# Covariance attention with a ring of 24 tiles: two lags in the order of loads and stores

### What does this kernel compute?

```python
# x: (16, 256, 128, 128) fp32, IC = 32
b, c, h, w = x.shape
m = h * w
xf = x.reshape(b, c, m)
g_x = einsum('ic,bcm->bim', g_w, xf) + g_b[None, :, None]
t = einsum('ic,bcm->bim', theta_w, xf) + theta_b[None, :, None]
mu = mean(t, axis=-1)
sigma = einsum('bim,bjm->bij', t, t) / m - mu[:, :, None] * mu[:, None, :]
attn = softmax(sigma / sqrt(ic), axis=-1)
y = einsum('bij,bjm->bim', attn, g_x)
w_y = einsum('ci,bim->bcm', w_w, y) + w_b[None, :, None]
return (w_y + xf).reshape(b, c, h, w)
```

### Which lines change?

`free` is the number of refills that may have been issued behind the store of u. Before, it is u + 1 (a lag of none) at the last store of each image and at u = REFILLS - 1, and u - 3 (a lag of four) otherwise. After, the lag is none at u = REFILLS - 1 alone, two at the last store of each image and at the first eight stores of the whole run (u < 8), and four otherwise.

```diff
     LOAD_LAG = 4
+    SHORT_LAG = 2
...
             for u in range(IMAGES * UNITS):
                 store(u)
-                catch_up = u % UNITS == UNITS - 1 or u == REFILLS - 1
-                free = u + 1 if catch_up else u + 1 - LOAD_LAG
+                short = u < UNITS // 2 or u % UNITS == UNITS - 1
+                lag = 0 if u == REFILLS - 1 else SHORT_LAG if short else LOAD_LAG
+                free = u + 1 - lag
                 while refilled < min(free, REFILLS):
                     refill(refilled)
                     refilled += 1
```

### What does the profiler show before the change?

One profiled execution on the slowest core, in us unless ns is written; L12 is line 12 of the kernel. 1 busy time (PEld: TensorE's weight loads), 2 busy tenths in 40 slices (PEclk: granted clock), 3 DMA queues, 4 the chain that ended last, 5 costly groups with the idle time before them and its releaser, 6 DMA issues.

```text
span 1298.8 us, 18859 instructions
## 1 busy us (share of the span) xinstructions
PE 1048.5 (81%) x7392; PEld 345.5 (27%) x7392; DVE 430.5 (33%) x483; ACT 466.4 (36%) x578; POOL 605.3 (47%) x263
## 2 busy tenths in 40 slices
PE   6797988869888796788988869788797788978885
PEld 2223232222322222232232322322223132222321
DVE  1232333423334232232333313334232342323333
ACT  1243433424334242242433424334242343424343
POOL 0263653616546263362645616456262463625547
PEclk9999999989999999798999989999898899999997
DMA  9999999999999999999999999999999999999978
GB/s 390 422 399 426 426 425 425 425 426 423 425 426 426 427 398 426 399 398 426 426 426 426 426 422 389 425 426 426 418 400 426 407 411 426 426 426 399 425 324 358
DMA packets 73996, 538.20 MB, mean 414 GB/s; under 512 B 8224, under 2 KB 8384, under 8 KB 8384
## 3 DMA queue, kind: packets, MB, share of 16 engines
q1 hardware_dynamic: 73728, 536.90, 99.4%
q10 hardware_dynamic: 192, 0.13, 0.0%
HBM read 268.57 MB, written 268.44 MB: 413 GB/s over the span
## 4 chain that ended last, share of the span: by engine, by line
issue 51%; POOL 41%; PE 4%; DVE 2%; POOLq 1%; ACT 1%; DVEq 0%; ACTq 0%
POOL ring L221 41%; PE ps_out L274 2%; DVE ring L414 2%; PE ps_t L240 1%; PE ps_s L247 1%; POOLq L220 1%; PE ps_y L257 1%; ACT t_sb L338 0%; POOLq L95 0%; DVE tT L408 0%; ACT ring L353 0%; POOL shift L214 0%; PE ps_s L287 0%; ACT y_sb L343 0%; PE ps_s L281 0%
## 5 line engine op out<-in xcount | busy, mean ns | idle before, releaser
L221 POOL TENSOR_TENSOR ring<-ring,shift 128x1024 f32<-128x1024 f32 x240 | 566.0, 2358 | 664.0 <-ACT shift L353 664.0
L274 PE MATMUL ps_out<-y_sb,v_sb 32*128 32x512 f32 x2048 | 375.5, 680 | 146.8 <-DVE ring L414 98.9
L414 DVE SCALAR_TENSOR_TENSOR ring<-ps_out,weights_sb,ring 128x1024 f32<-128x1024 f32 x256 | 325.6, 1272 | 321.6 <-PE ps_out L274 321.6
L353 ACT ACTIVATE shift<-ps_out,weights_sb 128x1024 f32<-128x1024 f32 x240 | 267.5, 1115 | 454.9 <-POOL ring L221 375.9
L240 PE MATMUL ps_t<-ring,weights_sb 128*32 128x512 f32 x2048 | 261.7, 625 | 42.2 <-DMA ring<-in_x_dram 34.3
L257 PE MATMUL ps_y<-ring,weights_sb 128*32 128x512 f32 x2048 | 285.6, 636 | 0.0
L408 DVE STREAM_TRANSPOSE tT<-t_sb 128x512 f32<-128x512 f32 x128 | 91.2, 712 | 492.1 <-ACT t_sb L338 465.8
L274 PEld LDWEIGHTS ps_out<-y_sb,v_sb 32*128 32x128 f32 x2048 | 104.4, 192 | 416.5 <-DVE ring L414 224.2
L247 PE MATMUL ps_s<-tT 128*128 128x129 f32 x1024 | 154.5, 295 | 31.0 <-DVE tT L408 31.0
L338 ACT ACTIVATE t_sb<-ps_t,weights_sb 128x512 f32<-128x512 f32 x128 | 88.0, 688 | 245.6 <-PE ps_t L240 245.6
L247 PEld LDWEIGHTS ps_s<-tT 128*128 128x128 f32 x1024 | 129.3, 198 | 144.1 <-DVE tT L408 75.7
(11 more groups left out here) (24 smaller groups left out, 46.7 us busy)
## 6 DMA issues: line engine op xcount, KB each, us to landing
ring<-in_x_dram SPq DMA_DIRECT2D x256, 1024.0 KB, 18.7
out_dram<-ring SPq DMA_DIRECT2D x256, 1024.0 KB, 16.4
weights_sb<-in_weights_dram ACTq DMA_DIRECT2D x1, 98.0 KB, 5.3
w_sb<-in_w_wT_dram ACTq DMA_DIRECT2D x1, 32.0 KB, 5.8
```

The costliest lines, as they stand in the source:

```text
L221: pool.tensor_tensor(block_x, block_x, shift_of(image, n, r), ALU.add).then_inc(shift_added, 1)
L274: mm = pe.matmul(ps_out[:, k, c, :], v_sb[rows, bass.ts(k, P)], y_sb[rows, n % 2, :], start=True, stop=True)
L353: act.activation(shift_of(image, n, r), ps_out[:, ACT_K, :, :], ACT.Identity, bias=w_bias[:, ACT_K:ACT_K + 1]).then_inc(wy_copied, 1)
L414: dve.scalar_tensor_tensor(out=block_x, in0=ps_out[:, DVE_K, :, :], scalar=w_bias[:, DVE_K:DVE_K + 1], in1=block_x, op0=ALU.add, op1=ALU.a ...
```

### How fast was the old version?

| | |
|---|---|
| time, median of 3 | 1299.4 us (1298.12 to 1300.01) |
| profiled execution: time, span | 1300.72 us, 1298.8 us |
| DMA moved | 538.20 MB, mean 414 GB/s |
| busy: PE, POOL, ACT, DVE | 1048.5, 605.3, 466.4, 430.5 us |
| a load of 1 MB, issue to landing, median | 18.7 us |
| a store of 1 MB, issue to landing, median | 16.4 us |

### What did the forecast say?

The prediction took the bandwidth of the one DMA queue as the bound. It summed 1299.4 - 1.6 (start) - 0.8 (image ends) = 1297.0 us, with a range of 1288 to 1305 us.

### Did it help?

Run time stayed within half a per cent, up by 0.38%.

The change made the kernel slower: 1303.29 us (median of 22 runs, 1301.12 to 1308.59) against 1298.94 us (median of 22 runs, 1295.64 to 1303.93). The ratio is 1.0038, with a 95% interval of 1.0030 to 1.0047, so 4 to 6 us were lost. The profiled execution after took 1302.63 us, its span is 1300.8 us.

A forecast was written before the change was run, and what follows sets the result against it.

The forecast's parts named there:

- The bound: Whole kernel: one DMA queue moves 537 MB; at 426 GB/s that is 1260 us of the 1298.8 us span.
- The stall it saw behind an image's end: Behind the gap at an image's end: 306 GB/s over 5 us, 1.4 us lost; cause left open.
- The start: First stores: a lag of two brings the first load some 6 us sooner, winning about 1.6 us.
- the thin queue: After the first loads: 309 GB/s at 73 to 76 us, 317 at 82 to 85, losing 0.82 and 0.77 us.
- The image ends: Two of five loads move behind the next image's third and fourth stores; the queue should just not run dry.
- this margin: At image ends: work until about 28 us after the last store's issue, next store 24 us after the catch-up's start.
- The small gain at the ends: All image ends: SyncE free some 10 us sooner, no block of five stores; 0.8 us won in all.
- The way to a slower end: Queue runs dry before the next image's stores, 0.6 us at each of 14 ends: 1306 us; slower given 0.22.

### Why was the prediction right and wrong?

The main cause of the measured outcome: at every third image end TensorE stands still for 5.5 to 5.9 us at the hardware loop's back edge, and the next image's first store comes 26 to 28 us after the last one. With two loads fewer behind that last store 7 to 13 of the 16 DMA engines run out of work before it comes, where at most one did, and the transfers behind it land late. With the lag of two at these four ends alone the kernel took 1304.16 us against 1297.82 us (ratio 1.0057); with the loop unrolled no engine ran out there and the same lag cost nothing that could be told from noise (ratios 1.0014 without it, 1.0015 with it).

**The bound.** The prediction said that the bandwidth of the one queue bounds the kernel, and that only time below 426 GB/s can be won or lost. That fits: the windows with a loss or a gain are windows of the DMA queue, and no engine has other work than before. What was missing is whose time counts. It treated the queue as one server, but the 16 DMA engines drift apart, by 0.4 us at the first load and by up to 9.0 us later. The fast ones run out first, and that costs nothing as long as the slowest reports stay on time. The stall it saw behind an image's end, 306 GB/s over 5 us, was of this kind: over the same stores the slowest engine was 0.4 us late. The Trainium skill, "DMA: Bandwidth & Descriptors", section "Why a DMA increments its semaphore by 16 and not by 1", says that the engines of one transfer finish independently and that only the full count means landed; the trace agrees, with the reports of one store between 526.7 and 535.2 us.

**The start.** A lag of two in the first half image was to give the thin queue its first load sooner and win 1.6 us. With this half of the change alone the kernel took 1295.56 us against 1297.82 us, 2.3 us less (ratio 0.9982, 0.9969 to 0.9994). Right, and a little larger. In the traced execution of the whole change little of it shows: from 75 to 85 us the queue moved 381 GB/s, against 366 before and 424 with this half alone.

**The image ends.** Here the prediction failed. It said that the queue has work until about 28 us after the last store's issue, that the next store comes 24 us after the start of the catch-up (the five loads issued together behind an image's last store) at the latest, and that it should therefore just not run dry. The step that failed is the one from this margin to no loss. Its sum, 20.3 us for five loads and 7.4 us for three, starts where the catch-up starts (515.33 us before), and not at the issue of the last store (511.3 us) as it says; so does its 24 us. The margin of some 4 us that this leaves is real, but it is the slowest engine's: with the change that engine had 3.7 us left at the end of image 6, and 2.8 to 5.8 us at the four long ends. The fastest had nothing left at the end of image 6 even before the change, and with it had been idle for 0.4 to 3.8 us at these four ends. As the queue was taken for one server, the prediction didn't ask for it, nor what a thin queue costs the slowest engine, which never ran dry there: its reports came 8.6 us late in sum against 1.9 us before, 7.5 us of it on the first two loads behind the gap. Why they come late while that engine still has work isn't shown. The step also read two ends and didn't ask whether they were alike: one was an ordinary one (24.9 us from the last store to the next), the other stood at the loop's back edge (28.3 us).

**The small gain at the ends.** 0.8 us were to be won there because stores no longer come in a block of five and SyncE is free 10 us sooner. SyncE is (its three loads took 10.11 us in place of 20.19 us), but with the lag of two at the ten ordinary ends alone the kernel took 1296.16 us against 1297.82 us, ratio 0.9995 (0.9980 to 1.0011): no gain can be told from none, and no loss either.

**The way to a slower end.** The prediction named it and didn't take it: the queue runs dry ahead of the next image's stores, 0.6 us at each of 14 ends, for 1306 us. The mechanism was near the right one, as most of the engines run dry and not all; its place was not: it acts at four ends, for 6.3 us in all or 1.6 us each, less 2.3 us at the start. That its total came within 3 us of the measured 1303.29 us is luck, as fewer ends cost more each. 1303.29 us lies inside the range of 1288 to 1305 us, on the other side of 1298.94 us than the 1297.0 us that were forecast.

**The dose.** With no catch-up at all at the four long ends the kernel took 1311.84 us, 14.0 us more than before, and the queue moved 12 GB/s over 4 us of one such end. It bears the reading out: once all 16 engines, the slowest too, are out of work when the store is issued, the cost is more than double the 6.3 us of the lag of two there.

### What carries over to other kernels?

Before a load is deferred across a gap in the stores, measure the longest such gap, not a typical one, and ask what the fastest and the slowest of the DMA engines still have to do when it closes. Look for gaps with the period of the hardware loop. Where a queue is the bound, a low mean rate is only a loss if the slowest engine's reports come late; here they did at the four ends where 7 to 13 of the 16 engines had run out, and by 1.8 us at one end where none had. A catch-up that seems to block the issuing engine for 20 us may be the stock that carries the queue over a wait. Of the two halves of this change one gained 2.3 us and is worth having alone.

### What did the runs show of the hardware that was not expected?

- The 16 DMA engines of one saturated queue drift apart: the reports for one 1 MB transfer lay within 0.4 us at the first load, 3.5 us apart at the end of the first eight stores, 8.4 us at the end of image 6 and at most 9.0 us. At the end of image 6 15 engines lay within 5.4 us and one came 3.1 us behind the next. The instruction queue moved 66 packets, 1.08 MB, beside the data; whether these are what holds one engine back wasn't tried.
- The back edge of the hardware loop cost TensorE 5.5 to 5.7 us each time; in straight-line code the same place cost 0.5 us. Unrolling by itself did not make the kernel faster (ratio 1.0014, 1.0000 to 1.0028): the slowest reports at these four ends were 1.9 us late in sum with and without it.
- After a stretch in which most engines had run out, the next loads behind the stores came late as well: with no catch-up at the four long ends, the slowest engine's report for the first store came 3.0 to 4.3 us late and that for the first load behind it another 1.3 to 1.5 us. With the whole change the loads behind the three stores came 0.8 to 1.5 us late at three of these ends, although the slowest engine had had issued work all along.
